# Rotary and cross attention as one pipeline of 32 items

### Which function is being tuned?

```python
x = _layernorm(x + _L0_ffn_ref(...))             # scaled attention, then routed experts
x = _layernorm(x + _L1_attn_ref(x, w_qkv, w_out, b_out))        # rotary
x = _layernorm(x + _L1_xattn_ref(x, ctx_512, ctx_512, Wq, bq, Wk, bk, Wv, bv, Wo, bo))   # cross
x = _layernorm(x + _L1_ffn_ref(...))             # experts

# rotary: q, k, v all from x; q and k are rotated by position
qkv = (x @ w_qkv.T).reshape(n, t, 3, H, HD)
q = _rope(q, cos, sin)
k = _rope(k, cos, sin)
scores = jnp.einsum('nthd,nshd->nhts', q, k) * scale + bias
# cross: q from x, k and v from the context
qh = (q @ Wq + bq).reshape(B, LQ, HEADS, D_K).transpose(0, 2, 1, 3)
kh = (k @ Wk + bk).reshape(B, LKV, HEADS, D_K).transpose(0, 2, 1, 3)
vh = (v @ Wv + bv).reshape(B, LKV, HEADS, D_K).transpose(0, 2, 1, 3)
```

### What was edited?

`attention` takes a list of stages. An item's stage is taken from its number, and each role uses the weights, biases and operations of its own item. The rotary and the cross stage become one call with 32 items and 35 steps. The load of a cross block waits for the store of the same block, by a semaphore. The weights for the experts are issued at the start of the joint call, and `kdiag` is cleared once for both.

```diff
-def at(stage, b):
-    return At(stage, b) if 0 <= b < NB else None
+def at(stages, i):
+    return At(stages[i // NB], i % NB) if 0 <= i < NB * len(stages) else None
...
-def attention_steps(eng, stage, step):
-    for b in range(NB + 3):
-        step(*(at(stage, b - back) for back in range(4)))
+def attention_steps(stages, step):
+    for i in range(NB * len(stages) + 3):
+        step(*(at(stages, i - back) for back in range(4)))
...
                     wait(sp, xb_done, a.n - 1)
-                    sp.dma_start(x[a.p][:], X_IN[stage][a.b]).then_inc(x_loaded[a.p], 16)
-                    if stage == CROSS:
+                    if a.stage == CROSS:
+                        sp.wait_ge(x_stored[a.p], 16 * (NB // 2 * STORED_BEFORE[ROTARY] + a.half + 1) + 16)
+                    sp.dma_start(x[a.p][:], X_IN[a.stage][a.b]).then_inc(x_loaded[a.p], 16)
+                    if a.stage == CROSS:
                         sp.dma_start(cx[a.p][:], t["ctx"][a.b]).then_inc(x_loaded[a.p], 16)
...
-                for b in range(4):
-                    if stage in X_IN:
-                        load(at(stage, b))
+                items = NB * len(stages)
+                for i in range(4):
+                    if stages[0] in X_IN:
+                        load(at(stages, i))
                 for to, what in prefetch:
                     sp.dma_start(to, what).then_inc(big_loaded, 16)
-                for b in range(NB):
-                    if b + 4 < NB and stage in X_IN:
-                        load(at(stage, b + 4))
-                    if stage in X_OUT:
-                        store(at(stage, b))
+                for i in range(items):
+                    a, b = at(stages, i), at(stages, i + 4)
+                    if b and b.stage in X_IN:
+                        load(b)
+                    if a.stage in X_OUT:
+                        store(a)
...
-                        if stage == CROSS:
+                        if p.stage == CROSS:
                             for k in range(KT):
-                                pe.matmul(QKB[:, 0:D], xT[:, k, :], wqkv[:, stage, k, 0:D], start=k == 0, stop=k == KT - 1)
+                                pe.matmul(QKB[:, 0:D], xT[:, k, :], wqkv[:, p.stage, k, 0:D], start=k == 0, stop=k == KT - 1)
...
-        attention(ROTARY, None, [])
         with ExitStack() as scope:
 
             x5 = scope.enter_context(nc.sbuf_tensor("x5", [P, NB, D], F32))
...
-            attention(CROSS, x5, [(w7g[:], t["w7g"]), (w7u[:], t["w7u"]), (w7d[:], t["w7d"])])
+            attention([ROTARY, CROSS], x5, [(w7g[:], t["w7g"]), (w7u[:], t["w7u"]), (w7d[:], t["w7d"])])
```

More of the change, by code:

```diff
@@ L62, in __init__ @@
     def __init__(self, stage, b):
+        self.stage = stage
         self.b, self.n, self.half, self.p, self.q = b, b + NB * stage, b // 2, b % 2, b % 4
-def at(stage, b):
-    return At(stage, b) if 0 <= b < NB else None
+def at(stages, i):
+    return At(stages[i // NB], i % NB) if 0 <= i < NB * len(stages) else None
 def wait(eng, sem, value):
@@ L322, in program, with attention @@
         start.close()
-        def attention(stage, kept, prefetch):
+        def attention(stages, kept, prefetch):
             scope = ExitStack()
             def sb(name, shape, dt=F32):
-                return scope.enter_context(nc.sbuf_tensor(f"{name}_{stage}", shape, dt))
+                return scope.enter_context(nc.sbuf_tensor(f"{name}_{stages[0]}", shape, dt))
             x = [sb(f"x_{i}", [P, D]) for i in range(2)]
@@ L363, in attention @@
             gated = sb("gated", [P, D])
-            if stage == CAUSAL:
+            if stages[0] == CAUSAL:
                 fill = sb("fill", [P, ROW])
@@ L367, in attention, with attention_sp @@
             TL, TR = TB[:, 0:D], TB[:, D:2 * D]
-            def attention_sp(sp, stage):
+            def attention_sp(sp):
                 def load(a):
@@ L380, in store, with x_count @@
                     sp.wait_ge(ln_done, a.n + 1)
-                    sp.dma_start(X_OUT[stage][a.b], xo[a.p][:]).then_inc(x_stored[a.p], 16)
-                for b in range(4):
-                    if stage in X_IN:
-                        load(at(stage, b))
+                    sp.dma_start(X_OUT[a.stage][a.b], xo[a.p][:]).then_inc(x_stored[a.p], 16)
+                items = NB * len(stages)
+                for i in range(4):
+                    if stages[0] in X_IN:
+                        load(at(stages, i))
                 for to, what in prefetch:
                     sp.dma_start(to, what).then_inc(big_loaded, 16)
-                for b in range(NB):
-                    if b + 4 < NB and stage in X_IN:
-                        load(at(stage, b + 4))
-                    if stage in X_OUT:
-                        store(at(stage, b))
+                for i in range(items):
[4 more added lines that the diff above has]
+                        store(a)
                 prefetched[0] += 16 * len(prefetch)
                 wait(sp, big_loaded, prefetched[0])
-                if stage in X_OUT:
+                if stages[0] in X_OUT:
                     for i in range(2):
-                        sp.wait_ge(x_stored[i], 16 * (NB // 2) * (STORED_BEFORE[stage] + 1) + 16)
-            def x_count(a, stage):
-                return (a.half + 1) * (32 if stage == CROSS else 16) + 16 * (NB // 2) * LOADED_BEFORE[stage]
+                        sp.wait_ge(x_stored[i], 16 * (NB // 2) * (STORED_BEFORE[stages[0]] + 1) + 16)
+            def x_count(a):
+                return (a.half + 1) * (32 if a.stage == CROSS else 16) + 16 * (NB // 2) * LOADED_BEFORE[a.stage]
             def x_in(a):
-                return kept[:, a.b, :] if stage == SCALED else x[a.p][:]
+                return kept[:, a.b, :] if a.stage == SCALED else x[a.p][:]
             def x_out(a):
-                return xo[a.p][:] if stage in X_OUT else kept[:, a.b, :]
+                return xo[a.p][:] if a.stage in X_OUT else kept[:, a.b, :]
             def keep_kT(copy, r):
@@ L415, in stored, with attention_pe @@
             def stored(l):
-                return l.half * 16 + 16 * (NB // 2) * STORED_BEFORE[stage] + 16
-            def attention_pe(pe, stage):
+                return l.half * 16 + 16 * (NB // 2) * STORED_BEFORE[l.stage] + 16
+            def attention_pe(pe):
                 def transposes(dst, src_of, n, inc):
@@ L445, in step @@
                         probs_to_keys(c, 1)
-                    if l and stage != SCALED:
-                        product(l, wo[:, stage], proj_made)
-                    if l and stage == SCALED:
+                    if l and l.stage != SCALED:
+                        product(l, wo[:, l.stage], proj_made)
+                    if l and l.stage == SCALED:
                         product(l, gatew, gate_made)
                     if p:
-                        if stage in X_IN:
-                            pe.wait_ge(x_loaded[p.p], x_count(p, stage))
+                        if p.stage in X_IN:
+                            pe.wait_ge(x_loaded[p.p], x_count(p))
                         wait(pe, qT_kept, 2 * p.n - 1)
-                        if stage == CROSS:
+                        if p.stage == CROSS:
                             pe.transpose(VB[:, KT * P:(KT + 1) * P], cx[p.p][:], ident[:])
@@ L470, in step @@
                             wait(pe, kT_kept[i], 2 * p.n)
-                        if stage == CROSS:
+                        if p.stage == CROSS:
                             for k in range(KT):
-                                pe.matmul(QKB[:, 0:D], xT[:, k, :], wqkv[:, stage, k, 0:D], start=k == 0, stop=k == KT - 1)
-                            ins = pe.matmul(QKB[:, D:2 * D], xT[:, KT, :], wqkv[:, stage, 0, D:2 * D], start=True, stop=True)
+                                pe.matmul(QKB[:, 0:D], xT[:, k, :], wqkv[:, p.stage, k, 0:D], start=k == 0, stop=k == KT - 1)
+                            ins = pe.matmul(QKB[:, D:2 * D], xT[:, KT, :], wqkv[:, p.stage, 0, D:2 * D], start=True, stop=True)
                         else:
                             for k in range(KT):
-                                ins = pe.matmul(QKB[:], xT[:, k, :], wqkv[:, stage, k, 0:2 * D], start=k == 0, stop=k == KT - 1)
+                                ins = pe.matmul(QKB[:], xT[:, k, :], wqkv[:, p.stage, k, 0:2 * D], start=k == 0, stop=k == KT - 1)
                         ins.then_inc(qkv_made, 1)
@@ L487, in step @@
                     if p:
-                        if stage == CROSS:
-                            ins = pe.matmul(VB[:, 0:D], xT[:, KT, :], wqkv[:, stage, 0, 2 * D:3 * D], start=True, stop=True)
+                        if p.stage == CROSS:
+                            ins = pe.matmul(VB[:, 0:D], xT[:, KT, :], wqkv[:, p.stage, 0, 2 * D:3 * D], start=True, stop=True)
                         else:
                             for k in range(KT):
```

(91 more changed lines are left out.)

### What does the profiler show before the change?

One profiled execution on the slowest core, in us unless ns is written; L12 is line 12 of the kernel. 1 busy time (PEld: TensorE's weight loads), 2 busy tenths in 40 slices (PEclk: granted clock), 3 DMA queues, 4 the chain that ended last, 5 costly groups with the idle time before them and its releaser, 6 DMA issues. The chain is left out here.

```text
span 1688.8 us, 30010 instructions
## 1 busy us (share of the span) xinstructions
PE 1491.5 (88%) x9760; PEld 1119.3 (66%) x9761; DVE 1196.0 (71%) x2551; ACT 788.0 (47%) x2075; POOL 423.9 (25%) x523
## 2 busy tenths in 40 slices
PE   6999989999999979999627886799996999779997
PEld 4666678998998946666424453466664677568886
DVE  4888864555455668888324776699995999767777
ACT  4677732122112157777303342567665777523332
POOL 2222131111010012233234776121111222260000
PEclk9999989999999989999758998899998999989999
DMA  5330010000010040000122120000003000000000
GB/s 174 121 117 15 1 51 26 25 12 26 11 37 0 0 199 11 11 10 10 63 96 56 57 67 26 17 20 26 20 17 123 20 20 16 1 1 1 13 14 25
DMA packets 37252, 65.81 MB, mean 39 GB/s; under 512 B 8068, under 2 KB 26501, under 8 KB 36364
## 3 DMA queue, kind: packets, MB, share of 16 engines
q1 hardware_dynamic: 33164, 51.82, 9.3%
q0 software_dynamic: 3968, 12.48, 2.0%
HBM read 45.54 MB, written 19.66 MB: 39 GB/s over the span
## 5 line engine op out<-in xcount | busy, mean ns | idle before, releaser
L549 ACT ACTIVATE probs<-bank,negmax 128x128 f32<-128x128 f32 x1024 | 288.3, 385 | 74.4 <-DVE negmax L707 74.2
L749 POOL TENSOR_TENSOR qlow<-qk,qhigh 128x512 fp32r<-128x512 f32 x64 | 82.1, 1282 | 533.4 <-ACT qhigh L593 533.4
L939 ACT ACTIVATE hid_high<-bank 128x512 fp32r<-128x512 f32 x128 | 76.6, 598 | 273.8 <-PE bank L894 273.8
L969 DVE SCALAR_TENSOR_TENSOR hid_low<-bank,hid_high 128x512 fp32r<-128x512 f32 x128 | 87.6, 689 | 140.2 <-ACT hid_high L939 137.6
L707 DVE TENSOR_REDUCE negmax<-bank 128x4 f32<-128x512 f32 x256 | 171.3, 683 | 16.5 <-PE bank L523 16.4
L703 DVE COPY probsT<-bank 128x512 f32<-128x512 f32 x256 | 169.7, 686 | 14.3 <-PE bank L422 12.5
L422 PE MATMUL bank<-ident,probs 128*128 128x128 f32 x1024 | 150.3, 280 | 0.0
L908 PE MATMUL bank<-wb_high,hid_high 128*128 128x256 f32 x512 | 144.4, 282 | 0.0
L910 PE MATMUL bank<-wb_high,hid_low 128*128 128x256 f32 x512 | 144.3, 282 | 0.0
L909 PE MATMUL bank<-wb_low,hid_high 128*128 128x256 f32 x512 | 144.1, 281 | 0.0
L522 PE MATMUL bank<-kdiag,qhT 128*128 128x512 f32 x256 | 129.9, 508 | 2.4 <-ACT probs L549 2.1
(11 more groups left out here) (272 smaller groups left out, 3452.9 us busy)
## 6 DMA issues: line engine op xcount, KB each, us to landing
routed_dram<-fill POOLq DMA_DIRECT2D x1, 5934.0 KB, 21.0
t_row<-routed_dram SPq DMA_DIRECT2D x23, 258.0 KB
w_raw<-in_wa SPq DMA_DIRECT2D x8, 512.0 KB, 3.2
w_raw<-in_wb SPq DMA_DIRECT2D x8, 512.0 KB, 3.2
wa<-in_wa SPq DMA_DIRECT2D x1, 4096.0 KB, 12.2
wb<-in_wb SPq DMA_DIRECT2D x1, 4096.0 KB, 22.0
x<-x_dram SPq DMA_DIRECT2D x32, 128.0 KB, 2.1
wqkv<-in_wqkv SPq DMA_DIRECT2D x1, 2304.0 KB, 9.3
```

The source lines that it names most:

```text
L549: ins = act.activation(probs[g][:, r, :], SB[g % 2][:, r * P:(r + 1) * P], ACT.Exp, bias=negmax[:, g, r:r + 1])
```

### How fast was the old version?

| | before |
|---|---|
| median of three runs | 1698.25 us (1696.06 to 1698.65) |
| the profiled execution's own time | 1690.62 us |
| its span | 1688.8 us |
| TensorE matmul busy | 1491.5 us, 88% |
| VectorE busy | 1196.0 us, 71% |
| ScalarE busy | 788.0 us, 47% |
| GpSimd busy | 423.9 us, 25% |

### What did the forecast say?

VectorE and TensorE together were taken to bound the kernel. Replacing the 52.45 us seam by 34.2 us of full steps saves 18.3 us, with 0 to 2 us allowed for the weights; forecast 1680 us, range 1675 to 1686.

### What happened to the run time?

Run time went down by 1.3%.

| | before | after |
|---|---|---|
| median in the first comparison | 1697.84 us (1696.06 to 1698.65, 4 runs) | 1676.90 us (1666.77 to 1680.01, 4 runs) |
| ratio to before, 95% interval | | 0.9868 (0.9825 to 0.9911) |
| median in the second comparison | 1693.76 us (1686.61 to 1701.70, 22 runs) | 1675.71 us (1671.04 to 1680.79, 5 runs) |
| ratio to before, 95% interval | | 0.9907 (0.9877 to 0.9938) |
| the profiled execution's own time, its span | 1690.62 us, 1688.8 us | 1680.01 us, 1678.2 us |

The kernel became 18 to 21 us faster by the medians (1693.76 - 1675.71 = 18.05, 1697.84 - 1676.90 = 20.94). The ratios are estimates of their own, not the quotients of the two medians (0.9877 and 0.9893); by them the gain is about 22 and 16 us.

What follows compares the result with a forecast made beforehand.

Steps and rivals of the forecast that it cites:

- the three filling and three emptying steps with the barrier: Seam between rotary and cross stages: 52.45 us from last rotary cast to first full cross step, claimed to go.
- three full steps of 11.4 us: Same stretch after the change: three steps of mixed items, 34.2 us, saving 18.3 us, all on the path.
- 4.68 us: Barrier with the store and first load: time TensorE does nothing, its clock at 0.50 of full.
- half a microsecond in a full rotary step: Full rotary step: VectorE and TensorE both busy for all but half a microsecond or so of 12.48 us.
- a mixed step: Seam after the change: the projecting role is a cross item, so 11.4 us, against 12.51 rotary and 11.37 cross.
- the 4 MB of weights: Expert weights moved to the start of the rotary stage: about 12 us of transfer, costing 0 to 2 us.
- the clearing of `kdiag`: Clearing between the stages that goes: it was under the load; no separate gain counted.
- the loads of cross blocks: Cross loads in the joint pipeline: they wait for stores made many steps earlier, which costs nothing.
- The rival: 16 cross items keep the rotary pace, giving back 18.2 us; with 2 us for weights 1700 us; slower had 0.02.

### Why was the prediction right?

The main cause of the gain is that rotary and cross items share the steps at the seam. Before, the stretch from the last rotary item's cast into `kdiag` to the first cross step with all roles at work took 52.45 us; after, it takes 33.62 us, 18.83 us less. With one joint call but three empty positions between the stages, so that nothing overlaps though the barrier is gone, it took 45.60 us and the kernel 1685.81 us, between the 1693.76 us of before and the 1675.71 us of after measured beside it. So about 12 us of the 18.8 are the overlap, with the clock that stays up by it, and about 7 us the barrier and the wait for the first load. With one empty position it took 38.64 us, 5.02 us more than with none, while the granted clock stayed at 1.00 all through: the overlap is worth time at full clock too.

Step by step:

- The prediction took the three filling and three emptying steps with the barrier, 52.45 us, to become three full steps of 11.4 us, 34.2 us, which gives 18.3 us. Measured: 11.21, 11.20 and 11.21 us, 33.62 in all. The step was mis-sized by 0.2 us: 11.37 us was the first full step behind the filling ones, and the next of before took 11.22 (1316.80 to 1328.02).
- It read 4.68 us as the time in which TensorE does nothing at the barrier. The whole pause was 7.51 us (1272.12 to 1279.63). Nothing in its sum hung on that. It also had VectorE idle for half a microsecond in a full rotary step of 12.48 us; it was 0.79 us.
- It took a mixed step to cost what a cross step costs, as only the projecting role differs. That held from the first mixed step on, while three of the four roles still worked on rotary items.
- It allowed 0 to 2 us for the 4 MB of weights beside the rotary's first steps. Measured 0: the rotary items took 184.94 us against 184.99, and two separate calls with the weights moved alone took 1692.81 us against 1693.76, ratio 1.0002 (0.9984 to 1.0020).
- It took the clearing of `kdiag` to be hidden under the load, and the loads of cross blocks to wait for nothing. The first is seen in the trace of before: the clearing ended at 1279.43, while TensorE waited for the load of the context until 1279.63. The second is seen in the full pace of the cross items.
- Not foreseen: the cross items behind the seam run at a steady 11.21 us, where some steps before took 11.37, 145.79 us against 146.47 from the first full step on. That adds 0.68 us. Part of it, 0.16 us, is the first full step behind a gap, 11.37 us in both kernels of two calls and with three empty positions; three more steps of 11.38 us are found only in the two kernels of two calls. Why stays open; the weights aren't it.
- The rival, cross items kept at the rotary's pace of 12.5 us, didn't occur.

So the two attentions together give 383.91 - 364.35 = 19.56 us, and a second trace gives 364.39. The medians say 20.9 us in the first comparison and 18.1 in the second, against a forecast of 18.3 (1680 us forecast, 1676.9 measured). The profiled executions differ by only 10.6 us, since in the changed kernel's first trace the stretch behind the attentions took 6.6 us longer (236.90 to 243.49 us), and the attentions began 2.4 us later (1070.36 against 1067.99), behind a longer routing. In a second trace of the same kernel the stretch behind took 237.26 us, and in a kernel of two separate calls 242.64, so this is chance and no price of the change. The prediction gave no thought to how much the untouched stages vary; its range had room for it.

Of the cold clock: at the seam of before the granted clock is 0.50 of full, 1.2 of 2.4 GHz, after TensorE's emptying steps and 7.51 us without work. The first cross projections (2.08, 1.06 and 1.06 us of matmuls) take 1.03, 0.59 and 0.59 in the joint pipeline, 2.0 us less. The Trainium skill, page "TensorE: Matmul & The Clock Gate", section "What's actually happening", says the array runs at 1.2 GHz when idle or cold and at 2.4 GHz when busy; by that rule the trace agrees. What the clock alone is worth of the 12 us was not tried apart. An estimate of its size: over the seam TensorE was busy for 37.76 us with three empty positions, at a mean granted clock of 0.93, and for 33.70 us with one, at 1.00, so the cold clock goes with some 4 us of busy time, not all of it on the path.

### What carries over to other kernels?

Where two stages run the same software pipeline with a barrier between, price the seam from the trace: the stretch from the last full step of one to the first full step of the other, less one full step for each role beyond the first, three with these four roles. Here 52.45 - 33.6 gave the gain, and most of it was in the overlap of items, not in the barrier: taking the barrier away but keeping empty slots gave 7 of 19 us.

Compare stretches between the same two instructions, not spans: the two attentions repeat to 0.04 us, while the untouched last stage moved by up to 6.6 us from trace to trace. In the first pair of traces such movement hid 9 of 19.6 us.

### What did the runs show of the hardware?

One VectorE subtraction of 128x512 with both inputs in SBUF, 0.69 us as a rule, took 8.64 to 12.65 us in six traces where GpSimd ran its splits back to back, with 16 GpSimd instructions during the shortest and 25 during the longest. In the changed kernel's first trace the last split ends at 1489.09; the subtraction then at work ends at 1489.64, and those that start from 1495.98 to 1508.49 take 0.69 us each. The product just ahead of it in the same traces, with one input in PSUM, took 0.69 us while GpSimd was as busy. The length differs between executions of one kernel, 12.65 and 9.22 us, and TensorE then waits: in the changed kernel's first trace it worked 5.76 of the 12.65 us, and later it got through 4.93 us of work in the 10 us from 1484.71, at clock 0.50. The Trainium skill, page "SBUF — State Buffer", section "Who interferes with whom", says that a VectorE operation with two SBUF inputs contends with a GpSimd instruction that reads SBUF, that the shared pair of ports is an exclusive lock, that issue order decides who blocks, and that `tensor_reduce` never contends on this chip. The choice of victim agrees with the trace: an operation with two SBUF inputs was long, the product with one was not. If the lock were given up after each instruction and the waiting engine came next, the subtraction would wait for one GpSimd instruction; it waited over 16 to 25, and there the measurement decides. That GpSimd is the cause is argued from the coincidence in these traces; no run took its work away.

In the routing, the same TensorE groups took different lengths from trace to trace: VectorE's additions that wait for them started 3.46, 5.01 and 3.42 us apart in the kernel before (843.30, 846.76, 851.77, 855.19), and 5.02, 5.01 and 3.41 us apart in the changed one (844.50, 849.52, 854.53, 857.94). Counted from the copy that begins the stage (833.51 and 832.91), the last is at 21.68 and 25.03 us, and the first already at 9.79 and 11.59 us. In the four other traces the last is at 18.88 to 25.80 us. Why the lengths differ was not looked into.
